# Last attention on two query tiles per core, and a first FFN that works by tile pairs

## The diff under test

The last attention gets a function of its own. Keys and values are still made for all 512 tokens, queries for two tiles only: tiles 0 and 3 on one core of a pair, 1 and 2 on the other, picked from the transposed tokens with the factor `half`. The program is the same on all cores, so the first query tile is computed against key tiles 0 and 1 and the second against all four, and a mask built from the factor is added on TensorE for what the core's tile must not see; GpSimd's clearing and `own_half` go, and the residual is picked inside the attention. In the first FFN the up tiles are evacuated, and both maxima taken, by pairs; the chunk chain begins after the gate's maximum, interleaved with the evacuations; the up maximum and its scale come after the gate's second scale; the integers of up go to a dense buffer, and the rescaled gate goes into the lower halves of `G` in place.

```diff
+OT = TPB // 2
+QW = OT * P
+HALF_ORDER = (2, 0, 3, 1)
...
+def half_attention(k, c, name, h, w, x, cx, late, front):
+
+    nc = k.nc
...
+        def width(p):
+            return T if HALF_ORDER[p] // 2 else QW
...
+            def qk(p):
+                m, W = HALF_ORDER[p], width(p)
+                if p == 0:
+                    pe.wait_ge(s["ex"], col["x", 1] + 1)
+                if p == 1:
+                    pe.wait_ge(s["xq"], 2)
+                src = xf if m // 2 else xq
...
+            def rows(g, i):
+                if i == 0:
+                    pe.wait_ge(ld[g], LOADS)
+                bank = row_slot(row["max", g, i])
+                if i < 2:
+                    nc.tensor.matmul(s.ps[:, bank, :], c.identb[:, :],
+                                     hide[:, None, 0:QW].to_broadcast([P, 2, QW]), start=True, stop=False)
+                    for jj in range(2):
+                        j = 2 * i + jj
+                        mm = nc.tensor.matmul(s.ps[:, bank, jj * QW:(jj + 1) * QW], qs[g][0:R, j * QW:j * QW + P],
+                                              ks[g][0:R, j * T:j * T + QW], start=False, stop=jj == 1)
+                else:
+                    j = i - 2
+                    nc.tensor.matmul(s.ps[:, bank, :], qs[g][0:R, j * QW + P:(j + 1) * QW],
+                                     ks[g][0:R, j * T:(j + 1) * T], start=True, stop=False)
+                    mm = nc.tensor.matmul(s.ps[:, bank, QW:T], c.identb[:, :], hide[:, QW:T], start=False, stop=True)
+                mm.then_inc(s["sc"], 1)
+
+            def columns(g, kt, part):
+                bank = col_slot(col["exp", g, kt, part])
+                masks = hide[:, kt * P:(kt + 1) * P]
+                if kt < 2:
+                    for jj in range(2):
+                        j = 2 * part + jj
+                        nc.tensor.matmul(s.ps[:, bank, jj * QW:(jj + 1) * QW], ks[g][:, j * T + kt * P:j * T + (kt + 1) * P],
+                                         qs[g][:, j * QW:(j + 1) * QW], start=jj == 0, stop=False)
+                    mm = nc.tensor.matmul(copy_rows(s.ps[:, bank, :], QW)[:, :, 0:P], masks,
+                                          c.identb[:, None, :].to_broadcast([P, 2, P]), start=False, stop=True)
+                else:
+                    nc.tensor.matmul(s.ps[:, bank, :], masks, c.identb[:, None, :].to_broadcast([P, GH, P]),
+                                     start=True, stop=False)
+                    for j in range(GH):
+                        mm = nc.tensor.matmul(s.ps[:, bank, j * P:(j + 1) * P], ks[g][:, j * T + kt * P:j * T + (kt + 1) * P],
+                                              qs[g][:, j * QW + P:(j + 1) * QW], start=False, stop=j == GH - 1)
+                mm.then_inc(s["st"], 1)
+
...
+            for g in range(NG):
+                pe.wait_ge(s["rp"], g + 1)
+                columns(g, 0, 0)
+                if g + 1 < NG:
+                    rows(g + 1, 3)
+                if g:
+                    values(g - 1, 3)
+                columns(g, 0, 1)
+                if g + 1 < NG:
+                    rows(g + 1, 4)
+                columns(g, 1, 0)
+                if g + 1 < NG:
+                    rows(g + 1, 5)
+                values(g, 0)
+                columns(g, 1, 1)
+                if g + 1 == NG:
+                    att_transposes(0)
+                columns(g, 2, 0)
+                if g + 2 < NG:
+                    rows(g + 2, 0)
+                if g + 1 < NG:
+                    maxima_to_rows(g + 1)
+                values(g, 1)
+                if g:
+                    back_to_tokens(g - 1)
+                columns(g, 3, 0)
+                if g + 2 < NG:
+                    rows(g + 2, 1)
...
+            def own_queries():
+                from_, to = xf.rearrange("p (i t n) -> p i t n", i=CT, n=P), xq.rearrange("p (i t n) -> p i t n", i=CT, n=P)
+                dve.wait_ge(s["ex"], col["x", 1] + 1)
+                nc.vector.tensor_scalar(to, from_[:, :, 0:TPB:TPB - 1, :], first, None, ALU.mult).then_inc(s["xq"], 1)
+                dve.wait_ge(s["xq"], 1)
+                nc.vector.scalar_tensor_tensor(to, from_[:, :, 1:3, :], second, to, ALU.mult, ALU.add).then_inc(s["xq"], 1)
...
+            def hidden_keys():
+                tile = [hide[:, t * P:(t + 1) * P] for t in range(TPB)]
+                ch.link(nc.vector.tensor_scalar(s["neg"][:, :], w.half[:, :], NEG, None, ALU.mult))
+                nc.vector.tensor_scalar(tile[0], c.causal[:, :], first, None, ALU.mult)
+                nc.vector.tensor_scalar(tile[1], c.causal[:, :], second, s["neg"][:, 0:1], ALU.mult, ALU.add)
+                nc.vector.tensor_scalar(tile[2], c.causal[:, :], second, None, ALU.mult)
+                nc.vector.tensor_scalar(tile[3], c.causal[:, :], first, s["neg"][:, 1:2], ALU.mult, ALU.add
+                                        ).then_inc(s["hide"], 1)
+
+            def maxima(g, i):
+                bank = wait_slot(row["max", g, i])
+                if i < 2:
+                    nc.vector.tensor_reduce(nm[g % 2][:, 2 * i:2 * i + 2], copy_rows(s.ps[:, bank, :], QW), AX.X, ALU.max
+                                            ).then_inc(s["mx"], 1)
+                else:
+                    nc.vector.tensor_reduce(nm[g % 2][:, GH + i - 2:GH + i - 1], s.ps[:, bank, :], AX.X, ALU.max
...
+            def own_tokens(v_, part):
+                every = v_[:, 0:TPB * C].rearrange("p (t n) -> p t n", n=C)
+                outer = every[:, 0:TPB:TPB - 1, :]
+                ch.settle()
+                if part == 0:
+                    ch.mark(nc.vector.tensor_scalar(outer, outer, first, None, ALU.mult))
+                else:
+                    ch.mark(nc.vector.scalar_tensor_tensor(every[:, 0:OT, :], every[:, 1:3, :], second, outer,
+                                                           ALU.mult, ALU.add))
+
+            def beside(g, kt):
+                if g == 0:
+                    one = normalise_tile(kt)
+                    if kt == TPB - 1:
+                        ch.mark(one)
+                if g == 1:
...
+            for g in range(NG):
+                if g + 1 < NG:
+                    maxima(g + 1, 3)
+                    maxima(g + 1, 4)
+                beside(g, 0)
+                if g + 1 < NG:
+                    maxima(g + 1, 5)
+                    split(g + 1)
+                beside(g, 1)
+                if g + 2 < NG:
+                    maxima(g + 2, 0)
+                if g:
+                    back_to_tokens(g - 1)
+                beside(g, 2)
+                if g + 2 < NG:
+                    maxima(g + 2, 1)
+                if g + 1 < NG:
+                    spread_rows(g + 1)
+                if g + 2 < NG:
+                    maxima(g + 2, 2)
+                beside(g, 3)
+            back_to_tokens(NG - 1)
...
+            def exponentials(g, kt):
+                if 4 * g + kt >= 2:
+                    act.wait_ge(s["ov"], 4 * g + kt - 1)
+                for part in range(2 if kt < 2 else 1):
+                    bank = wait_slot(col["exp", g, kt, part])
+                    nc.scalar.activation(pt[kt % 2][:, part * T:(part + 1) * T], s.ps[:, bank, :], ACT.Exp
+                                         ).then_inc(s["ex"], 1)
...
-            def up_integers(n):
-                return part(U, n).bitcast(I16).rearrange("p (n h) -> p n h", h=2)[:, :, 0]
+            def gate_scaled(n):
+                return part(G, n).bitcast(U16).rearrange("p (n h) -> p n h", h=2)[:, :, 0]
 
             Gi = big.enter_context(nc.sbuf_tensor("f0_Gi", [P, FT * N], I16))
...
                         ("mo", NW, F32), ("m1", 4, F32), ("warm", 1, F32)]) as s:
...
-                FIRST = 5
+                sigb = [w.gate[:, 0:W], early.nat[:, 2 * early.UNIT:2 * early.UNIT + W]]
+                UP_DVE, UP_ACT = (0, 1, 3, 5), (2, 4, 6, 7, 8, 9, 10, 11)
+                SEEN_EARLY = 6
+
+                def up_integers(n):
+                    if n % 2:
+                        return part(Gi, n)
+                    return s["xfb"][:, n // 2 * (W // 2):(n // 2 + 1) * (W // 2)].bitcast(I16)
...
+                def pair_of(v, p):
+                    b, m = divmod(2 * p, FT)
+                    return copy_rows(v[:, :], N)[:, m:m + 2, b * T:(b + 1) * T]
+
+                def pair_banks(p):
+                    return s.ps[:, 2 + 2 * p % 6:4 + 2 * p % 6, :]
...
-                            dve.wait_ge(s["tr"], 2 * B)
-                        if i > FIRST and (i - FIRST) % 2:
-                            gated((i - FIRST) // 2)
-                    largest_of_half(1)
-                    for n in range((HALF - FIRST) // 2, NW):
+                        for m in range(FT // 2):
+                            largest_gate(FT // 2 * b + m)
+                    largest_of(0, s["mx"][:, 0:PAIRS], s["seen"], PAIRS)
+                    dve.wait_ge(s["all"], 1)
+                    scale(ch, "maxg", col["sx"], "sg", "rg")
```

(199 more changed lines are left out.)

342 lines of the change are left out of this document (331 added, 11 removed).

## The program it belongs to

```python
# L0 FFN: 16-bit quantisation, every scale is a maximum over all 4 sequences
x = act_qdq(x)                                   # scale = max|x| / 32767
up = act_qdq(x @ lpbq_dequant(w_up).T)           # 256 -> 768
gate = act_qdq(x @ lpbq_dequant(w_gate).T)
sig = fixed_qdq_u16(sigmoid(gate))
gate = act_qdq(gate * sig)
o = act_qdq(gate * up)
return o @ lpbq_dequant(w_down).T
...
# L3 attention: causal, 16 heads of 16 channels
xn = _ln(x, g_attn, b_attn)
q, k, v = split(xn @ qkv_w + qkv_b)
attn = softmax(where(causal, -inf, q @ k.T / 4)) @ v
attn = attn @ out_w + out_b
x = x + attn
xs, vs = _ln(x, g1, b1), 0
for _ in range(8):                               # per token, no mixing of tokens
    u = tanh(attn @ w_ctx + xs @ w_x + b_inl)
    vs = vs + 0.1 * (u - xs - vs)
    xs = xs + 0.1 * vs
x = x + xs
x = x + gelu(_ln(x, g2, b2) @ ff_w1 + ff_b1) @ ff_w2 + ff_b2
```

## Baseline

| | us |
|---|---|
| median of 3 runs | 962.76 (960.72 to 962.85) |
| profiled execution, its time | 958.0 |
| span of its slowest core (core 4) | 956.3 |
| first FFN: gate products begin, up products begin, up products end, last chunk's product ends | 387.9, 431.8, 475.7, 508.6 |
| last attention: first transposes, first row scores, last output added | 814.9, 834.7, 896.7 |
| TensorE, VectorE, ScalarE, GpSimd busy | 837.5, 621.6, 398.0, 84.2 |

### Its profile

The page is one execution under the profiler, slowest core; times in us unless marked ns, Lnnn a source line. Parts: engine busy times, 40 slices in busy tenths (PEclk is TensorE's granted clock), DMA queues, the critical chain, the costliest instruction groups (busy, mean ns, idle before and its releaser), DMA issues. The chain is left out here.

```text
span 956.3 us, 13421 instructions; the slowest of 8 cores (951.9 to 956.3 us)
## 1 busy us (share of the span) xinstructions
PE 837.5 (88%) x4824; PEld 490.5 (51%) x4833; DVE 621.6 (65%) x1328; ACT 398.0 (42%) x672; POOL 84.2 (9%) x237
## 2 busy tenths in 40 slices
PE   8997598999999998999907899989988898898786
PEld 6885356566556565444304433344465565454465
DVE  1674466677886897647987498277532688385483
ACT  1215236444433343347884537510104421546334
POOL 1001001112011120000000002020000000013000
PEclk9899799999989999999858999999999999999999
DMA  8820873764464900000001482030000020470000
GB/s 230 278 76 23 166 100 77 108 114 79 93 95 70 160 34 17 1 0 1 1 0 35 128 209 81 1 132 0 1 0 1 1 67 0 95 214 2 1 1 12
DMA packets 90981, 64.63 MB, mean 68 GB/s; under 512 B 55707, under 2 KB 82081, under 8 KB 90530
## 3 DMA queue, kind: packets, MB, share of 16 engines
q1 hardware_dynamic: 86930, 62.98, 29.8%
q10 hardware_dynamic: 3984, 0.79, 0.4%
HBM read 50.12 MB, written 13.63 MB: 67 GB/s over the span
## 5 line engine op out<-in xcount | busy, mean ns | idle before, releaser
L1275 DVE TENSOR_REDUCE a_nmf<-a_ps 128x1 f32<-128x512 f32 (+3 forms) x108 | 65.7, 664 | 21.4 <-PE a_ps L901 13.2
L2610 DVE TENSOR_REDUCE a_nmf<-a_ps 128x2 f32<-128x384 f32 (+1 forms) x112 | 63.7, 572 | 15.7 <-PE a_ps L2244 14.3
L146 PE MATMUL a_ps<-identb 128*128 128x512 bf16 x251 | 69.7, 396 | 0.8 <-PEq L104 0.8
L1667 ACT ACTIVATE a_pt<-a_ps 128x512 f32<-128x512 f32 (+1 forms) x108 | 56.7, 590 | 26.6 <-PE a_ps L913 21.1
L2925 ACT ACTIVATE a_own<-a_ps 128x512 f32<-128x512 f32 x64 | 38.2, 597 | 43.6 <-PE a_ps L2268 43.1
L898 PE MATMUL a_ps<-a_ks_,a_qs 96*128 96x512 bf16 (+3 forms) x128 | 45.5, 357 | 7.6 <-DMA a_ks_<-a_scratch 5.5
L3871 PE MATMUL m_r_ps<-m_wq,m_r_xfb 128*128 128x512 f32 x96 | 45.1, 633 | 2.5 <-DVE m_r_prod L4216 2.5
L2240 PE MATMUL a_ps<-a_maskb,identb 128*128 128x384 bf16 (+1 forms) x112 | 39.1, 349 | 7.5 <-DMA a_ks_<-a_far_scratch 5.2
L3470 PE MATMUL f0u_ps<-f0u_xfb,f_up 128*128 128x512 f32 x96 | 44.6, 629 | 0.0
L3470 PE MATMUL f0u_ps<-f0u_xfb,a_rows 128*128 128x512 f32 x96 | 42.0, 593 | 0.7 <-ACT f0u_xfb L3405 0.7
L2244 PE MATMUL a_ps<-a_ks_,a_qs 96*128 96x192 bf16 (+1 forms) x256 | 39.1, 244 | 0.0
(11 more groups left out here) (601 smaller groups left out, 1850.2 us busy)
## 6 DMA issues: line engine op xcount, KB each, us to landing
a_qs<-a_scratch SPq DMA_DIRECT2D x24, 192.0 KB, 3.8
a_ks_<-a_scratch SPq DMA_DIRECT2D x24, 192.0 KB, 4.8
a_scratch<-a_hib SPq DMA_DIRECT2D x24, 128.0 KB
a_scratch<-a_midb SPq DMA_DIRECT2D x24, 128.0 KB
a_scratch<-a_lob SPq DMA_DIRECT2D x24, 128.0 KB
a_qs<-a_scratch SPq DMA_DIRECT2D x24, 128.0 KB, 5.0
a_ks_<-a_scratch SPq DMA_DIRECT2D x24, 128.0 KB, 5.2
m_wq<-in_m_wqkv SPq DMA_DIRECT2D x1, 3072.0 KB
```

Of the source, the lines that this page charges most:

```text
L146: k.nc.tensor.matmul(s.ps[:, bank, :], c.identb[:, :], c.identb[:, None, :].to_broadcast([P, TPB, P]), start=True, stop=True)
L1275: nc.vector.tensor_reduce(nm[x.par][:, first:first + n_], scores, AX.X, ALU.max).then_inc(s["mx"], 1)
L1667: nc.scalar.activation(to, copy_rows(s.ps[:, bank, 0:heads * (T - q0)], T - q0), ACT.Exp).then_inc(s["ex"], 1)
L2610: nc.vector.tensor_reduce(nm[x.par][:, first:first + n_], copy_rows(s.ps[:, bank, 0:n_ * W], W), AX.X, ALU.max).then_inc(s["mx"], 1)
```

## Expected

In the last attention, with nothing beside it, TensorE was busy about nine tenths and VectorE eight. Lead 6, groups 13, output projection 1.5 and selection 2.5 made 23 us saved, all on the path: 939 us, range 930 to 948.

## Timing with the edit

New time over old: 0.9752, so faster.

The changed kernel takes 938.33 us (median of 4 runs, 934.54 to 943.20); the kernel before took 962.81 us beside it. The ratio is 0.9752, with a 95% interval of 0.9724 to 0.9781: 24.5 us faster. Some executions of a kernel have one die's cores at a lower clock and last longer (1004.02 us in one with TensorE's work put back); only the others are compared. The profiled execution took 937.9 us, with a span of 935.7 us on its slowest core (core 2).

A forecast was written before the change was run, and what follows sets the result against it.

The forecast's parts named there:

- the selection: After the last attention: its removal frees the next layer norm, held back for 2.5 us.
- the transfers ahead of the groups: Ahead of the last attention's first maximum: fewer query products and their transfers save 1.5 us, counted within the lead.
- the FFN: First FFN: earlier chunk chain against later up maxima, scale and longer tail; counted as nothing, plus or minus 3 us.
- The groups of heads: Last attention, spread to spread of maxima: 11.0 to 7.3 us a group; 13 us saved over three and a shorter fourth.
- The lead: Last attention, first maximum to first spread: 9.5 to about 5 us; with query products and transfers, 6 us saved.
- The output projection and its additions: End of the last attention: both halve, 1.5 us saved.
- The way to the other side: First FFN's up products: interleaved evacuations starve TensorE, its clock drops, about 40 us added, 980 us; chance of slower 0.03.

The follow-up runs named there:

- TensorE's work put back: Changed kernel with the first matmul into each score bank of the last attention made twice; 944.78 us, a single time from another chip.

## Afterwards

### Why the total was right, and which steps were not

**The main cause.** The last attention on half of the queries brings most of the gain: with the new attention and the old FFN the kernel took 0.9759 of the time of the kernel before (0.9694 to 0.9824), nearly the 0.9752 of the whole change; the new FFN with the old attention took 0.9959. The forecast was 939 us, where its terms, 23 us in all, give 939.8, and the time was 938.33. That it came so close is partly luck: the selection, counted with 2.5 us, gave nothing; the transfers ahead of the groups, counted with 1.5, gave 4.0; and the FFN, counted with nothing, gave about 4.

**The groups of heads: right in sum, but not group by group.** I counted 13 us over the four groups, by TensorE's work going from 9.2 to 6.5 us busy in ten and fewer maxima and exponentials. They went from 45.0 to 31.7 us. But I had taken the first group's 11.0 us for three groups, and 3.7 us saved in each: they saved 2.6, 2.6 and 3.1, and the fourth 5.0, where 2 were left for it. So the sum is right in part by luck. That TensorE's work sets the length of the groups is right for the greater part: with 6.6 us of matmuls put back into the four groups, 5.3 us came back. TensorE was busy for 39.2 us in the four groups before, core 4 (PE is the first busy time, the clock stands before the last two columns):

```profile
845.61:856.62 11.01, 10.85 (x89) 5.54 (x89) 9.37 (x18) 6.75 (x12) 2.86 (x7) 1.00 0.91 218
856.62:867.00 10.38, 9.55 (x90) 4.90 (x89) 8.57 (x17) 6.67 (x14) 3.56 (x9) 1.00 0.41 134
867.00:876.55 9.55, 8.11 (x72) 3.74 (x71) 6.93 (x15) 6.67 (x13) 3.60 (x9) 1.00 0.00 0
876.55:890.62 14.07, 10.70 (x86) 5.51 (x84) 1.37 (x3) 7.60 (x15) 3.99 (x10) 1.00 0.01 2
```

and for 29.2 after; at eight tenths of 10.0 that is about 8 of the 13 us, an estimate. Of the 39.2 and 29.2 us, 4.0 and 3.0 are filler products. Most of them stand ahead of the first group's column scores, which began 2.9 us after the spread's start before and 1.6 us with the change, a gain that I had not counted by itself. The rest comes from the halved maxima and exponentials and from GpSimd's clearing, which I did not separate. Below its present work TensorE is no longer the only limit: 5.4 us of mask products taken out of the four groups saved 2.1 us.

**The lead: one part right, one too small.** From the first maximum to the first spread, the nine score banks for fourteen saved 4.2 us, nearly as counted (4.5), on five of the eight cores; on the other three this took 6.8 us instead of 5.3. For the query products and their transfers I counted 1.5 us; it was 4.0. On the slowest cores of the two traces, the first load goes out 6.76 us after the first store instead of 8.51, the first row product follows the first load after 5.19 us instead of 6.77, and the first maximum needs two heads in its bank instead of four and follows after 0.71 us instead of 1.39. So the term was mis-sized: all three steps, the stores with the products, the loads and the first maximum's matmuls, became shorter. That it was the halved queries that shortened the first two was not tested by itself. The output projection and its additions gave 1.8 us, counted with 1.5.

**The selection: wrong.** I counted 2.5 us because it stood between the last addition and the next layer norm. With two passes of that kind put back, the stretch from the last addition to the last FFN's statistics stayed at 30.4 us on six of eight cores, and on all eight the reciprocal of the norm's root began 4.5 us after the last addition, as without them. VectorE's work ran beside TensorE's warm-up products (1.89 us), the turn of the context, its copy and a table load of 1.28 us on ScalarE, and these set the time of the root that the norm waits for: VectorE waited for it 3.14 us without the passes and 0.89 with them. VectorE's row followed the addition and preceded the norm, and I took that order for a wait. The 1.6 us that the trace of the changed kernel shows here were the clock: before, core 4's warm-up ran for 3.29 us with a granted clock of 0.58 in the 4 us around it, and core 3, at 1.00, had the 30.4 us already. With the old attention and the new FFN, seven cores of eight ran the warm-up at 1.00, so the selection does not bring the lower clock by itself.

**The FFN: 4 us that I had not counted.** I took its earlier chain and its longer tail to cancel, plus or minus 3. The chunk chain's last gate product on VectorE came 99.4 us after the first TensorE gate product before and 87.2 after; 12 us earlier. The first chunk ended 7.6 us earlier, where I had named 5 for the start, and the other eleven took 3.1 us each instead of 3.5. The tail behind it grew from 21.4 to 29.3 us, more than the 3 us that I saw. So the stage won 4.3 us on these cores, 3.6 by the medians of all cores, and the new FFN with the old attention took 4.0 us (1.5 to 6.5) off the kernel. The rows, before (core 4):

```profile
448.21 0.08 DVE L3347 DVE_READ_ACCUMULATOR2_ANT f0u_ms<- 128x1 f32 x1
...
487.20 0.08 DVE L3347 DVE_READ_ACCUMULATOR2_ANT f0u_ms<- 128x1 f32 x1
...
508.56 0.09 DVE L3395 DVE_READ_ACCUMULATOR2_ANT f0u_mo<- 128x1 f32 x1
```

and after (core 2), where the first of them ends chunk 1 of 12, the second chunk 12, and the last the last product with up:

```profile
440.94 0.08 DVE L3931 DVE_READ_ACCUMULATOR2_ANT f0u_ms<- 128x1 f32 x1
...
475.33 0.08 DVE L3931 DVE_READ_ACCUMULATOR2_ANT f0u_ms<- 128x1 f32 x1
...
504.60 0.08 DVE L3971 DVE_READ_ACCUMULATOR2_ANT f0u_mo<- 128x1 f32 x1
```

**The way to the other side did not come.** I had feared that TensorE starves in the up products until its clock falls to the lower level, for 40 us. It was busy without a gap, and its granted clock fell only to 0.81 to 0.90 per 10 us on core 2. The up products ran 46.4 us there, from the first start to the last, for 43.9 on core 4 before and 40.8 on cores 0 to 3. But the chunk chain, not TensorE, set the end: in all six kernels profiled with the new FFN it took 63.7 us on every core from the end of the first chunk to the last product, whether the up products took 43.5 or 48.0 us. Whether the change takes part in the lower clock is not shown; with the old FFN beside the new attention, on another chip, core 4 needed 46.3 us too.

### What to carry to other kernels

Work that is halved in a stage with nothing beside it pays on the path, and so does what feeds the stage: the stores and loads of the halved operand. Before counting a removed operation as time, look at what the next wait of every engine was for; an operation that comes right before a wait is not therefore its cause. After such a cut the engines can stand close together: here adding work to TensorE cost eight tenths of it, and taking some away gave back four.

### What the hardware showed that I had not expected

TensorE's granted clock can lie below 1.00 while TensorE is busy without a gap. Core 2 of the changed kernel, up products (busy us of PE first, the clock before the last two columns):

```profile
440.00:450.00 10.00, 10.00 (x20) 4.25 (x20) 8.33 (x13) 10.00 (x11) 0.00 (x0) 0.81 0.00 0
450.00:460.00 10.00, 10.00 (x22) 4.32 (x21) 9.48 (x15) 10.00 (x11) 0.00 (x0) 0.90 0.00 0
```

The 0.90 is a mean: the clock lay at 0.81 for 15 us, at 1.00 for over 6, and at 0.81 again for 15. Core 3 of the kernel before had 1.00 in the same products, and made them in 40.8 us instead of 46.4. What decides it is not settled here.

Writing 128x1024 results as 16-bit values with a stride, over the input, cost ScalarE 1.42 us, dense into another buffer 1.13 to 1.15 us; the stride and the place were not tested apart. Taking the maxima of two 128x512 tiles in one instruction took VectorE 1.22 us, instead of 0.68 for each alone or 1.27 for two back to back. The Trainium skill, "VectorE: DVE Perf Modes", section on the TRN2 errata, says that operations on SBUF sources pay a fixed extra latency for each instruction, so that one large tile pays it once. The trace agrees, with 0.15 us saved for a pair that ran one by one and 0.05 for a pair back to back.
